# Selective scan: the tiles of all images as one stream, with prologues and tails between tiles

## The chip, the core and the metric

The kernel runs on one core of one Trainium2 chip. The metric is the device time of one execution in microseconds. The core's engines are TensorE (PE in the rows, with PEld for its weight loads), Vector (DVE), Scalar (ACT), GpSimd (POOL) and Sync (SP), which here only issues transfers; sixteen DMA engines move data between memory and SBUF. Each engine runs its own instructions in order, and they wait for each other through semaphores.

## The reference, cut to what matters

Four residual blocks are applied to x of 8 images, 32 x 32 positions, 192 channels: an attention with rotary positions (A), a selective scan (B), an attention with relative positions (C) and a neighbourhood attention (D). Block B, on the group-normalised x:

```python
xz = x @ in_proj_w.T
xh, z = jnp.split(xz, 2, axis=-1)                       # 96 channels each
xc = silu(depthwise_conv3x3(xh, conv_w) + conv_b)
xs = the four reading orders of xc (rows, columns, and both reversed)   # K = 4
x_dbl = jnp.einsum('bkdl,kcd->bkcl', xs, x_proj_w)
dts, Bs, Cs = jnp.split(x_dbl, [R, R + N], axis=2)      # R = 12, N = 16 states
dts = softplus(jnp.einsum('bkrl,kdr->bkdl', dts, dt_projs_w) + dt_projs_b)
def step(h, inp):
    dA = jnp.exp(d_t[..., None] * As)
    h = h * dA + (d_t * u_t)[..., None] * B_t[:, :, None, :]
    y = jnp.einsum('bkcn,bkn->bkc', h, C_t)
y = sum of the four outputs (with the skip Ds * xs), each turned back
y = layernorm(y) * out_norm_g + out_norm_b
return (y * silu(z)) @ out_proj_w.T
```

## The kernel before

The blocks run one after the other, each over all 8 images, with the activations in memory between them; a block starts when the last store of the one before has landed. The change touches block B alone.

In B an image is worked on in 48 tiles: 4 directions times 12 tiles. A tile holds 8 of the 96 channels times 16 states on the 128 partitions, and the 1024 positions along the free axis. A tile takes these steps:

- A DMA loads its 8 rows of dt from memory (`dtd`, rows written earlier from SBUF) into one of four buffers `dts`, each row repeated over 16 partitions. SP issues the even tiles, ACT's queue the odd ones (`load_tile`, `odd_tile`, L1191). A load waits until the scan four tiles earlier (semaphore `h`) has freed the buffer.
- ACT turns it into the decay exp(dt * A) in place (L1370, semaphore `da`).
- TensorE spreads dt*u over the 16 states into one of two PSUM slots of `s2`, in two parts, high and low (`spread_du`, L1226). The spread of tile i+2 waits for the scan of tile i.
- Vector multiplies that by B (`input_term`, L1464) and runs the scan into one of three buffers `hs` (L1475).
- GpSimd multiplies by C (L1516) into one of six buffers `hc`.
- TensorE adds the states up into `px`, three tiles at a time in two halves (`fold`, L1241).

Once per direction come a projection for dt, one for B and one for C on TensorE (`project`, L1212), through the PSUM slot `s1`; the softplus of dt as seven ACT operations and four Vector operations (L1309 to L1330, L1427 to L1442); dt*u on Vector (L1450); its high part on ACT and its low part on Vector (L1455); and the store of dt to memory by SP (L1555). For directions 1 to 3 these are written between the tiles of the direction before. For direction 0 of an image they stand ahead of its tiles.

Once per image there is a prologue (statistics and normalisation, the two input products L1202, the convolution as nine Vector operations L1412 and L1415, two gates) and a tail (sum to SBUF, mean, variance, normalisation, gate, two output products L1289, residual L1504). The code is one function per engine and image, `scan_image_tensor`, `scan_image_scalar`, `scan_image_vector` and `scan_image_pool`, called for image after image; each writes prologue, 48 tiles, tail in that order, so all engines work on one image at a time. `scan_sync` issues the transfers. The order of the work is the order of this code; the constants are `KD` = 4 directions, `NG` = 12 tiles of a direction, `BANDS` = 3, `TILES` = 48, `DTS` = 4, `HSS` = 3, `HCS` = 6.

Of the kernel before, what the change touches and what calls it, by code (L numbers as in the profile page):

```python
# [174 lines left out]
class ScanSignals:  # L175
    def __init__(self, sem, L):
        self.xz_ps = sem(f"{L}_xz_ps")
        self.xh = sem(f"{L}_xh")
        self.z_gate = sem(f"{L}_z_gate")
        self.z_used = sem(f"{L}_z_used")  # L180
        self.u_conv = sem(f"{L}_u_conv")
        self.u_gate = sem(f"{L}_u_gate")
        self.u = sem(f"{L}_u")
        self.dtp_ps = sem(f"{L}_dtp_ps")
        self.mag = sem(f"{L}_mag")
        self.relu = sem(f"{L}_relu")
# [28 lines left out]
def allocate(nc, ctx):  # L215
# [103 lines left out]
    with ExitStack() as conv:  # L319
        m.pad = sb(conv, "pad", [CP, H + 2, W + 2])  # L320

    with ExitStack() as scan:
        m.dts = [sb(scan, f"dts{i}", [P, N]) for i in range(DTS)]
# [843 lines left out]
TILES = KD * NG  # L1167
PER = NG // BANDS
ORDER = [PER * band + v for v in range(PER) for band in range(BANDS)]

# [16 lines left out]
def load_tile(eng, m, b, i):  # L1187

    k, j = divmod(i, NG)
    rows = m.dtd[k % 2, DB * ORDER[j]:DB * (ORDER[j] + 1), :].rearrange("(d o) n -> d o n", o=1)  # L1190
    eng.dma_start(m.dts[i % DTS][:], rows.broadcast_to([DB, NS, N])).then_inc(m.s["B"].dt_in[i % DTS], 16)  # L1191


def scan_image_tensor(nc, pe, m, b):
    s = m.s["B"]
    turn = turns("B", b)
    norm_tensor(nc, pe, m, m.px[0:CP, 1, 0:2 * NC], turn)
    pe.wait_ge(m.i.xn, NC * turn + NC)
    for o in range(2):
        for f in range(NHF):  # L1200
            for kc in range(NC):
                last = nc.tensor.matmul(m.s2[0:CP, o, f * HF:(f + 1) * HF], m.inw[:, kc, o * CP:(o + 1) * CP],  # L1202
                                        m.xn[:, kc, f * HF:(f + 1) * HF], start=kc == 0, stop=kc == NC - 1)
        last.then_inc(s.xz_ps, 1)
    pe.wait_ge(s.u, b + 1)
    for f in range(NHF):
        nc.tensor.matmul(m.px[0:CP, f, :], m.diag[:], m.u[:, f * HF:(f + 1) * HF],
                         start=True, stop=False, skip_group_check=True)

    def project(k, wt, rows, f, ready):  # L1210

        nc.tensor.matmul(m.s1[0:rows, f, :], wt[:, k, :], steps_of(m.u[:], k, f, f + 1),  # L1212
                         start=True, stop=True).then_inc(ready, 1)

    def spread_du(i):

        k, j = divmod(i, NG)
        if j == 0:
            pe.wait_ge(s.du_lo, KD * b + k + 1)
        if i == 1:  # L1220
            pe.wait_ge(s.z_used, b + 1)
        if i >= 2:
            pe.wait_ge(s.h, TILES * b + i - 1)
        for f in range(NHF):
            for part in range(2):
                last = nc.tensor.matmul(m.s2[:, i % 2, f * HF:(f + 1) * HF], m.spread[:, ORDER[j], :],  # L1226
                                        m.duh[k % 2][:, part, f * HF:(f + 1) * HF], start=part == 0, stop=part == 1)
        last.then_inc(s.du_ps, 1)

    def fold(i, f):  # L1230

        pe.wait_ge(s.hc, TILES * b + i + 1)
        for t in range(i - BANDS + 1, i + 1):
            k, j = divmod(t, NG)
# [4 lines left out]
            else:  # L1239
                rhs = hc.rearrange("p (w h) -> p h w", h=H)[:, f * H // 2:(f + 1) * H // 2, :]  # L1240
            last = nc.tensor.matmul(m.px[32 * band:32 * (band + 1), f, :], m.fold[:, v, :], rhs, start=False,  # L1241
                                    stop=t >= TILES - BANDS, skip_group_check=True)
        last.then_inc(s.y, 1)

    for f in range(NHF):
        project(0, m.wdt, CP, f, s.dtp_ps)
    pe.wait_ge(s.dtp_used, NHF * KD * b + NHF)
    for f in range(NHF):
        project(0, m.xbw, P, f, s.brep_ps)
    pe.wait_ge(s.brep, NHF * KD * b + NHF)  # L1250
    for f in range(NHF):
        project(0, m.xcw, P, f, s.crep_ps)
    pe.wait_ge(s.crep, NHF * KD * b + NHF)
    for i in range(2):
        spread_du(i)
    for i in range(TILES):
        k, j = divmod(i, NG)
        f, back = j % 2, NHF * (KD * b + k) + j % 2 + 1
        if k + 1 < KD and j < 2:
            pe.wait_ge(s.crep, back)  # L1260
            project(k + 1, m.wdt, CP, f, s.dtp_ps)
        elif k + 1 < KD and j < 4:
            pe.wait_ge(s.dtp_used, back + NHF)
# [471 lines left out]
```

## Time and profile before

| | |
|---|---|
| median of 3 runs | 8041.63 us (8033.96 to 8047.45) |
| span of the profiled execution | 8047.3 us |
| TensorE busy | 6483.4 us (81%) |
| Vector busy | 5304.1 us (66%) |
| ACT busy | 3265.6 us (41%) |
| GpSimd busy | 1311.1 us (16%) |
| first load of block B issued | 1779.92 us |
| first scan of B begins | 1842.4 us |
| last scan of B begins | 4314.8 us |
| first operation of block C begins | 4351.03 us |

The profile's page gives busy shares over the whole span, which mix blocks with different limits; the lists by line, the windows and the timeline are needed for block B alone. Times in the rows are microseconds from the start of the span; a scan or a matmul that is listed at a time starts there. The clock in the windows is TensorE's granted clock as a share of its upper level of 2.4 GHz, so 0.5 is the lower level, 1.2 GHz. The DMA share in a window is the mean busy share of all sixteen DMA engines.

### The profile page before, as it was taken

The numbers are of one execution on the slowest core, as the hardware profiler recorded it, in microseconds if no ns is written. First come the engines' busy times: TensorE is split into PE (matmuls) and PEld (weight loads), VectorE is DVE, ScalarE is ACT, GpSimd is POOL, SyncE is SP. The second block draws the span as 40 slices with busy tenths as digits, with TensorE's granted clock in tenths as the row PEclk, the third lists the DMA queues.
The fourth block names the chain that finished last, engine by engine and source line by source line (L and its number), as shares of the span: only waits on it lengthen the run. The fifth ranks groups of instructions, "written<-read, shape, count | busy, mean of one in ns | idle before, by whom it ended". The sixth has DMA issues, their size and how long they took to land. (4 is left out here: it accounts for less than half of the span.)

```text
span 8047.3 us, 84058 instructions
## 1 busy us (share of the span) xinstructions
PE 6483.4 (81%) x31128; PEld 2521.5 (31%) x31128; DVE 5304.1 (66%) x5566; ACT 3265.6 (41%) x3578; POOL 1311.1 (16%) x804
## 2 busy tenths in 40 slices
PE   5999999976565665666666999999999998778877
PEld 1222222212222222222222444444444443333333
DVE  5777777767787686787777666666666664444444
ACT  2555555543233233232232444444444444333333
POOL 0111111003343352343432000000000000000001
PEclk8999999996676666766767999999999999889888
DMA  2111111113233242333332111111111100322222
GB/s 69 52 52 51 49 46 52 51 38 97 80 97 89 78 108 76 82 101 83 92 89 79 31 31 33 42 32 33 42 31 32 41 28 26 89 78 82 72 74 65
DMA packets 207236, 497.14 MB, mean 62 GB/s; under 512 B 50470, under 2 KB 55838, under 8 KB 206828
## 3 DMA queue, kind: packets, MB, share of 16 engines
q1 hardware_dynamic: 169963, 371.02, 16.2%
q10 hardware_dynamic: 26112, 100.67, 4.9%
q0 software_dynamic: 10752, 20.08, 0.9%
q8 instruction: 248, 4.06, 0.2%
q14 instruction: 161, 1.31, 0.1%
HBM read 367.20 MB, written 102.38 MB: 58 GB/s over the span
## 5 line engine op out<-in xcount | busy, mean ns | idle before, releaser
L933 DVE TENSOR_REDUCE mx<-ring 128x1 f32<-128x1024 f32 (+1 forms) x1920 | 2171.4, 1138 | 897.2 <-PE ring L678 376.5
L829 ACT ACTIVATE pt<-ring 128x1024 f32<-128x1024 f32 (+1 forms) x1920 | 1868.5, 981 | 2181.5 <-PE ring L704 1060.3
L1516 POOL TENSOR_TENSOR hc<-hs,crep 128x1024 f32<-128x1024 f32 x384 | 957.0, 2492 | 1595.8 <-DVE hs L1475 1542.8
L728 PE MATMUL px<-pt,vo 128*32 128x512 f32 (+3 forms) x8064 | 1188.8, 580 | 7.6 <-ACT pt L829 7.5
L1226 PE MATMUL ring<-duh,spread 96*128 96x512 f32 x1536 | 678.5, 583 | 635.2 <-DVE hs L1475 600.7
L675 PE MATMUL ring<-kb,qb 96*128 96x512 bf16 x3072 | 1076.8, 392 | 118.0 <-ACT pt L829 39.2
L702 PE MATMUL ring<-qb,kb 99*128 99x512 bf16 x3072 | 1071.8, 390 | 26.8 <-DVE mx L933 13.5
L1475 DVE TENSOR_TENSOR_SCAN hs<-dts,ring 128x1024 f32<-128x1024 f32 x384 | 878.0, 2286 | 264.5 <-ACT dts L1370 233.8
L678 PE MATMUL ring<-hot,rq 128*128 128x512 f32 x1536 | 803.4, 582 | 0.0
L704 PE MATMUL ring<-rq,hot 128*128 128x512 f32 x1536 | 800.7, 581 | 0.0
L1226 PEld LDWEIGHTS ring<-duh,spread 96*128 96x128 f32 x1536 | 382.1, 273 | 1198.3 <-DVE hs L1475 1006.2
L1039 POOL DMA_DIRECT2D reciprocals<-rdn x48 | 26.8, 559 | 4005.0 <-DVE rdn L969 4005.0
L1370 ACT ACTIVATE dts<-dts,arow 128x1024 f32<-128x1024 f32 x384 | 437.1, 1144 | 583.6 <-DMA dts<-dt_rows 337.8
L702 PEld LDWEIGHTS ring<-qb,kb 99*128 99x128 bf16 x3072 | 259.4, 97 | 1099.9 <-issue 649.2
L1241 PE MATMUL px<-hc,fold 128*32 128x512 f32 x1536 | 499.1, 1069 | 29.8 <-POOL hc L1516 29.8
L675 PEld LDWEIGHTS ring<-kb,qb 96*128 96x128 bf16 x3072 | 269.2, 98 | 792.7 <-issue 365.2
L1464 DVE TENSOR_TENSOR ring<-ring,brep 128x1024 f32<-128x1024 f32 x384 | 464.9, 1211 | 18.4 <-PE ring L1226 18.4
L918 DVE TENSOR_TENSOR rq<-ring,rq 32x1024 fp32r<-32x1024 f32 x192 | 233.5, 1216 | 328.9 <-ACT rq L816 328.7
L698 PE MATMUL ring<-qs,ks 114*128 114x384 f32 x768 | 230.2, 384 | 175.8 <-DMA qs<-nm 147.9
L678 PEld LDWEIGHTS ring<-hot,rq 128*128 128x128 f32 x1536 | 310.5, 202 | 10.6 <-issue 9.6
L704 PEld LDWEIGHTS ring<-rq,hot 128*128 128x128 f32 x1536 | 310.0, 202 | 0.0
L728 PEld LDWEIGHTS px<-pt,vo 128*32 128x32 f32 x8064 | 180.9, 109 | 388.5 <-issue 336.2
(168 smaller groups left out, 6027.8 us busy)
## 6 DMA issues: line engine op xcount, KB each, us to landing
dts<-dt_rows SPq DMA_DIRECT2D x192, 512.0 KB
dts<-dt_rows ACTq DMA_DIRECT2D x192, 512.0 KB
qk_parts<-part SPq DMA_DIRECT2D x192, 192.0 KB, 2.4
qb<-qk_parts SPq DMA_DIRECT2D x192, 96.0 KB
kb<-qk_parts SPq DMA_DIRECT2D x192, 96.0 KB
ocm<-os SPq DMA_DIRECT2D x576, 32.0 KB
rb<-reciprocals POOLq DMA_DIRECT2D x288, 64.0 KB, 2.6
qb<-qk_parts SPq DMA_DIRECT2D x192, 64.0 KB
```

Of the source, the lines that this page charges most:

```text
L675: last = nc.tensor.matmul(out[:, half], m.qb[u][0:BR, q], m.kb[u][0:BR, half], start=True, stop=L == "A")
L678: last = nc.tensor.matmul(out[:, half], m.rq[u][:, q], m.hot[:, half], start=False, stop=True)
L702: last = nc.tensor.matmul(out[:, half], m.kb[u][:, k], m.qb[u][:, half], start=True, stop=L == "A")
L704: last = nc.tensor.matmul(out[:, half], m.hot[:, k], m.rq[u][:, half], start=False, stop=True)
L728: last = nc.tensor.matmul(m.px[32 * g:32 * g + 32, h % 2, lo - f * HF:hi - f * HF], m.vo[img % 2][:, t, VW * head:VW * head + VC], pt[:, l ...
L829: nc.scalar.activation(pt, ps, ACT.Exp, scale=1.0 if L == "C" else HD ** -0.5).then_inc(s.pt, 1)
L933: nc.vector.tensor_reduce(out, ps, AX.X, ALU.max).then_inc(s.mx_used, 1)
L1226: last = nc.tensor.matmul(m.s2[:, i % 2, f * HF:(f + 1) * HF], m.spread[:, ORDER[j], :], m.duh[k % 2][:, part, f * HF:(f + 1) * HF], start ...
L1241: last = nc.tensor.matmul(m.px[32 * band:32 * (band + 1), f, :], m.fold[:, v, :], rhs, start=False, stop=t >= TILES - BANDS, skip_group_ch ...
L1464: nc.vector.tensor_tensor(m.s2[:, i % 2, :], m.s2[:, i % 2, :], m.brep[k % 2][:], ALU.mult).then_inc(s.bt, 1)
L1475: nc.vector.tensor_tensor_scan(m.hs[i % HSS][:], m.dts[i % DTS][:], m.s2[:, i % 2, :], 0.0, ALU.mult, ALU.add).then_inc(s.h, 1)
L1516: nc.gpsimd.tensor_tensor(m.hc[i % HCS][:], m.hs[i % HSS][:], m.crep[k % 2][:], ALU.mult).then_inc(s.hc, 1)
```

## The change

The per-image functions go. Each engine's program of B becomes one loop over turns (`scan_turns`): 4 directions ahead of the first tile, 32 directions with tiles, 2 behind, each of 12 turns. A turn (g, j) holds tile t = 12g + j, and `scan_place` names what else is due there: `due`, the direction one ahead, whose projections, softplus, dt*u, B, C and dt store fall on fixed turns j; `new`, the next image, whose statistics, normalisation, input products, convolution and gates are laid over the turns of the current image; `old`, the image before, whose sum, normalisation, gate and output products are laid over the first two directions.

Besides: softplus is one ACT operation (Softplus with the bias, read from PSUM, with a table load before and one after); the convolution's nine taps are scaled on ACT, and eight sums follow on GpSimd (`ADDS` places them); dt*u, the product with the inverse deviation and the products of the three gates go to GpSimd; squaring, the affine step and the sum's copy go to ACT. All short TensorE units share the PSUM slot `s1` in one fixed row; `claim` waits until the unit before has been read. SP issues all transfers, those of odd tiles too. Images have three SBUF buffers in place of two, dt and dt*u their own.

```diff
+        m.xs = [m.x[0], m.x[1], sb(scan, "x2", [CP, NC, N])]
         m.dts = [sb(scan, f"dts{i}", [P, N]) for i in range(DTS)]
-        m.zs = sb(scan, "zs", [CP, N])
+        m.zs = [sb(scan, f"zs{i}", [CP, N]) for i in range(2)]
         m.u = sb(scan, "u", [CP, N])
-        m.t0 = sb(scan, "t0", [CP, N])
-        m.t1 = sb(scan, "t1", [CP, N])
-        m.dt = m.xn[:, 0, :]
-        m.du = m.xn[:, 1, :]
+        m.ca = sb(scan, "ca", [CP, N])
+        m.y0 = sb(scan, "y0", [CP, N])
+        m.y1 = sb(scan, "y1", [CP, N])
+        m.dt = sb(scan, "dt", [CP, N])
+        m.du = sb(scan, "du", [CP, N])
...
+ADDS = {(1, 4): 1, (1, 6): 2, (1, 8): 3, (1, 10): 4, (2, 0): 5, (2, 2): 6, (2, 5): 7, (2, 7): 8}
...
+def scan_turns():
+    return [(g, j) for g in range(-KD, DIRS + 2) for j in range(NG)]
+def scan_place(g, j):
+    b, k = divmod(g, KD)
+    due = g + 1 if 0 <= g + 1 < DIRS else None
+    new = b + 1 if 0 <= b + 1 < B else None
+    old = b - 1 if 0 <= b - 1 < B else None
+    return (k, j), NG * g + j, due, new, old
...
+    def claim(unit):
+        kind, of = before.get(unit, (None, 0))
+        if kind == "dt":
+            pe.wait_ge(s.soft, of + 1)
+        if kind == "b":
+            pe.wait_ge(s.brep, of + 1)
...
+    def project(kind, due, wt, rows, ready):
+        claim((kind, due))
+        k = due % KD
+        if kind == "dt" and k == 0:
+            pe.wait_ge(s.u, due // KD + 1)
...
+            spread_du(t + 2)
+        if j == 1 and due is not None:
+            project("dt", due, m.wdt, CP, s.dtp_ps)
+        if at == (0, 2) and new is not None:
+            claim(("sums", new))
+            norm_tensor(nc, pe, m, m.s1[0:CP, 0, 0:2 * NC], turns("B", new))
+        if at == (1, 2) and old is not None:
+            pe.wait_ge(s.yz, old + 1)
+            outer("out0", old, 0)
+        if j == 3 and due is not None:
+            project("b", due, m.xbw, P, s.brep_ps)
+        if at == (0, 4) and old is not None:
+            pe.wait_ge(s.ysb, NHF * (old + 1))
+            average("mean", old, s.mean_ps)
+        if at == (1, 4) and old is not None:
+            outer("out1", old, 1)
+        if j == 5 and due is not None:
+            project("c", due, m.xcw, P, s.crep_ps)
+        if at == (0, 7) and old is not None:
+            pe.wait_ge(s.sq, old + 1)
+            average("var", old, s.var_ps)
+        if at == (0, 9) and new is not None:
+            inner("xh", new, 0, s.xh_ps)
+        if at == (0, 11) and new is not None:
+            inner("z", new, 1, s.z_ps)
+        if t % TILES == 3 and 0 <= t < ALL_TILES:
+            skip(t // TILES)
+        if 4 <= t <= ALL_TILES + 2 and t % BANDS == 1:
+            fold(t // BANDS - 1, 0)
+        if 4 <= t <= ALL_TILES + 2 and t % BANDS == 2:
+            fold(t // BANDS - 1, 1)
...
+    def softplus(due):
+        act.wait_ge(s.dtp_ps, due + 1)
+        if due:
+            act.wait_ge(s.dt_out, 16 * due)
+            act.wait_ge(s.scaled, due)
+        nc.scalar.activation(m.dt[:], s1[0:CP, :], ACT.Softplus, bias=m.dtb[:, due % KD:due % KD + 1]) \
+            .then_inc(s.soft, 1)
+        nc.scalar.preload_act_table_set("natural_log_exp_and_others")
...
+    def copy_b(due):
+        act.wait_ge(s.brep_ps, due + 1)
+        if due >= 2:
+            act.wait_ge(s.bt, NG * (due - 1))
+        nc.scalar.activation(m.brep[due % 2][:], s1, ACT.Copy).then_inc(s.brep, 1)
...
-    def magnitude(k):
-        act.wait_ge(s.dtp_used, NHF * (KD * b + k) + 2)
-        nc.scalar.activation(m.t1[:], m.dt[:], ACT.Abs).then_inc(s.mag, 1)
-        nc.scalar.activation(m.dt[:], m.dt[:], ACT.Relu).then_inc(s.relu, 1)
...
-        nc.scalar.activation(m.t1[:], m.t1[:], ACT.Exp, scale=-1.0).then_inc(s.ex, 1)
...
-        nc.scalar.activation(m.du[:], m.t0[:], ACT.Ln).then_inc(s.ln, 1)
...
+            nc.scalar.activation(out, window, ACT.Identity, bias=m.convb[:, 0:1], scale=m.convw[:, 0:1]) \
+                .then_inc(s.tap, 1)
+        else:
+            nc.scalar.activation(out, window, ACT.Copy, scale=m.convw[:, a:a + 1]).then_inc(s.tap, 1)
...
+    def residual(old, c):
+        x = m.xs[old % 3][:, c, :]
+        dve.wait_ge(s.out_ps, NC * old + c + 1)
+        nc.vector.tensor_tensor(x, s1[0:CP, :], x, ALU.add).then_inc(m.i.x_done, 1)
+    for g, j in scan_turns():
+        at, t, due, new, old = scan_place(g, j)
+        if 0 <= t < ALL_TILES:
+            input_term(t)
+            states(t)
...
+        if j == 9 and due is not None:
+            low_du(due)
+        if at == (1, 3) and old is not None:
+            residual(old, 0)
+        if at == (1, 5) and old is not None:
+            residual(old, 1)
...
-    for a in range(1, 9):
-        nc.vector.drain()
-        last = nc.vector.scalar_tensor_tensor(acc, m.pad[:, a // 3:a // 3 + H, a % 3:a % 3 + W],
-                                              m.convw[:, a:a + 1], acc, ALU.mult, ALU.add)
...
-    def correct(k):
-        dve.wait_ge(s.ln, KD * b + k + 1)
-        dve.wait_ge(s.relu, KD * b + k + 1)
-        nc.vector.scalar_tensor_tensor(m.t0[:], m.t0[:], 1.0, m.t1[:], ALU.subtract, ALU.subtract)
...
+    def scaled(due):
+        k = due % KD
+        pool.wait_ge(s.soft, due + 1)
+        if due:
+            pool.wait_ge(s.du_lo, due)
...
+    def add(new, a):
+        pool.wait_ge(s.tap, TAPS * new + a + 1)
+        if a >= 2:
+            pool.wait_ge(s.conv, (TAPS - 1) * new + a - 1)
+        nc.gpsimd.tensor_tensor(m.ca[:], m.ca[:], (m.y1 if a % 2 else m.y0)[:], ALU.add).then_inc(s.conv, 1)
...
+            readout(t)
+        if j == 4 and due is not None:
+            scaled(due)
+        if at == (0, 9) and old is not None:
+            normal(old)
+        if at == (1, 0) and old is not None:
+            gated(old)
+        if at in ADDS and new is not None:
+            add(new, ADDS[at])
+        if at == (2, 9) and new is not None:
+            gate_u(new)
+        if at == (2, 11) and new is not None:
+            gate_z(new)
...
+    def load_dt(t):
+        g, j = divmod(t, NG)
+        if j == 0:
+            sp.wait_ge(s.dt_out, 16 * (g + 1))
+        if t >= DTS:
+            sp.wait_ge(s.h, t - DTS + 1)
+        rows = m.dtd[g % 2, DB * ORDER[j]:DB * (ORDER[j] + 1), :].rearrange("(d o) n -> d o n", o=1)
+        sp.dma_start(m.dts[t % DTS][:], rows.broadcast_to([DB, NS, N])).then_inc(s.dt_in[t % DTS], 16)
...
+            store_dt(due)
+        if 0 <= t < ALL_TILES:
+            load_dt(t)
+        if at == (1, 10) and old is not None:
+            store(old)
+        if at == (2, 0) and new is not None and 3 <= new + 1 < B:
+            load(new + 1)
...
```

What becomes of the order shows on two engines. On Vector, behind the last tile of image 0 before; the scan is printed as SCALAR_TENSOR_TENSOR hs, the input term as TENSOR_TENSOR ring:

```order
L1475 SCALAR_TENSOR_TENSOR hs<-dts,ring 128x1024
L1489 COPY t<-px 96x1024
L1492 TENSOR_TENSOR t<-t,ring 96x1024
L1494 TENSOR_TENSOR xn<-t 96x1024
L1496 TENSOR_TENSOR t<-t 96x1024
L1498 TENSOR_SCALAR t<-t,lng,lnb 96x1024
L1500 TENSOR_TENSOR xn<-t,zs 96x1024
L1504 TENSOR_TENSOR x<-ring,x 96x1024 x2
L396 BN_STATS gn<-x 96x6 x4
L402 BN_AGGR mv<-gn 96x2 x2
L404 TENSOR_TENSOR gt<-mv 96x2
L406 TENSOR_TENSOR mv<-mv,gt 96x2
```

And on Vector in the changed kernel, in the first direction of image 1 (L413 to L417 and L423 normalise image 2, L1562 centres image 0's output):

```order
L413 COPY gs<-ring 96x4
L415 TENSOR_TENSOR gt<-gs 96x2
L417 TENSOR_TENSOR gv<-gs,gt 96x2
L1541 TENSOR_TENSOR ring<-ring,brep 128x1024
L1549 SCALAR_TENSOR_TENSOR hs<-dts,ring 128x1024
L1541 TENSOR_TENSOR ring<-ring,brep 128x1024
L1549 SCALAR_TENSOR_TENSOR hs<-dts,ring 128x1024
L1562 TENSOR_TENSOR y<-y,ring 96x1024
L1541 TENSOR_TENSOR ring<-ring,brep 128x1024
L1549 SCALAR_TENSOR_TENSOR hs<-dts,ring 128x1024
L423 TENSOR_SCALAR xn<-x,gs,gr 96x1024 x2
```

The tail of one image and the normalisation of another now stand between the tiles of a third.

On SP's queue before, from the last direction of image 0 into image 1 (six loads for twelve tiles; the others stand on ACT's queue):

```order
L1555 DMA dt_rows<-xn 96x1024
L1191 DMA dts<-dt_rows 128x1x1024 x6
L390 DMA x_B<-x 96x2x1024
L384 DMA x<-x_A 96x2x1024
L1555 DMA dt_rows<-xn 96x1024
```

And on SP's queue in the changed kernel, in the middle of the stream:

```order
L1692 DMA dt_rows<-dt 96x1024
L1702 DMA dts<-dt_rows 128x1x1024 x3
L1685 DMA x_B<-x 96x2x1024
L1702 DMA dts<-dt_rows 128x1x1024 x2
L1680 DMA x<-x_A 96x2x1024
L1702 DMA dts<-dt_rows 128x1x1024 x7
L1692 DMA dt_rows<-dt 96x1024
```

All twelve loads of a direction stand on this queue, the dt store of the next direction stands four loads ahead of its use, and an image's store and load stand among the tile loads.

## Rows read from the trace of the kernel before

**Rows 1.** The page's slices, 40 of 201 us: Vector's busy tenths, TensorE's clock.

```profile
DVE  5777777767787686787777666666666664444444
PEclk8999999996676666766767999999999999889888
```

**Rows 2.** Scans by line (count: min/median/max ns, first and last start): all, images 0, 1.

```profile
L1475 DVE TENSOR_TENSOR_SCAN hs<-dts,ring x384: 2285/2287/2290, 1842.4 to 4314.8; 128x1024 f32<-128x1024 f32 x192
L1475 DVE TENSOR_TENSOR_SCAN hs<-dts,ring x48: 2285/2287/2289, 1842.4 to 2072.7; 128x1024 f32<-128x1024 f32 x48
L1475 DVE TENSOR_TENSOR_SCAN hs<-dts,ring x48: 2285/2286/2290, 2161.2 to 2388.6; 128x1024 f32<-128x1024 f32 x48
```

**Rows 3.** Timeline (start, us, engine, line, operation): where block B starts, where C starts.

```profile
1779.92 5.42 SPq L384 DMA_DIRECT2D x<-x_A  x2
...
4351.03 1.52 DVE L868 MEMSET vo<- 128x1752 f32 x1 [4.76 <-DMA x_B<-x]
```

**Rows 4.** By line on Vector: the input term, dt*u, its low part.

```profile
L1464 DVE TENSOR_TENSOR ring<-ring,brep x384: 1202/1208/1233, 1837.0 to 4313.5; 128x1024 f32<-128x1024 f32 x192
L1450 DVE TENSOR_TENSOR xn<-xn,u x32: 1220/3760/4101, 1831.1 to 4248.5; 96x1024 f32<-96x1024 f32 x32
L1455 DVE TENSOR_TENSOR duh<-xn,duh x32: 1194/1196/1223, 1833.5 to 4259.6; 96x1024 fp32r<-96x1024 f32 x32
```

**Rows 5.** Timeline of ACT near image 0's end: first and last of six decays.

```profile
2039.87 1.15 ACT L1370 ACTIVATE dts<-dts,arow 128x1024 f32<-128x1024 f32 x1 [3.02 <-DMA dts<-dt_rows]
...
2060.89 1.16 ACT L1370 ACTIVATE dts<-dts,arow 128x1024 f32<-128x1024 f32 x1 [3.00 <-DMA dts<-dt_rows]
```

**Rows 6.** Windows: us, busy PE PEld DVE ACT POOL, PEclk, DMA share, GB/s.

```profile
2028.00:2070.00 42.00, 31.82 (x99) 11.50 (x102) 39.40 (x24) 12.05 (x11) 28.13 (x12) 0.81 0.51 132
1842.40:2075.00 232.60, 160.10 (x398) 57.72 (x398) 204.86 (x113) 80.61 (x83) 117.17 (x47) 0.69 0.42 109
2104.00:2115.00 11.00, 4.76 (x7) 1.91 (x8) 5.28 (x18) 0.50 (x2) 0.00 (x0) 0.57 0.52 144
2466.00:2470.00 4.00, 0.01 (x1) 0.04 (x1) 2.63 (x3) 1.53 (x2) 0.00 (x0) 0.50 0.33 98
```

**Rows 7.** Timeline of TensorE: spread, fold and projection, each at both clocks.

```profile
2048.99 2.07 PE L1226 MATMUL ring<-duh,spread 96*128 96x512 f32 x4 [2.31 <-DVE hs L1475]
...
2041.99 1.20 PE L1226 MATMUL ring<-duh,spread 96*128 96x512 f32 x4 [1.31 <-DVE hs L1475]
...
2050.99 2.26 PE L1241 MATMUL px<-hc,fold 128*32 128x512 f32 x6
...
2039.62 1.06 PE L1241 MATMUL px<-hc,fold 128*32 128x512 f32 x6
...
2144.71 3.78 PE L1212 MATMUL ring<-u,xcw 96*128 96x512 f32 x4 [4.14 <-ACT brep L1335]
...
2138.59 1.98 PE L1212 MATMUL ring<-u,xbw 96*128 96x512 f32 x4 [0.77 <-ACT xn L1309]
```

**Rows 8.** By line: GpSimd's readout, its 96x1024 product in block A, ACT's table load.

```profile
L1516 POOL TENSOR_TENSOR hc<-hs,crep x384: 2337/2375/3337, 1844.9 to 4317.2; 128x1024 f32<-128x1024 f32 x192
L1052 POOL TENSOR_TENSOR ocm<-ocm,rb x24: 2329/2352/2374, 355.3 to 8031.6; 96x1024 f32<-96x1024 f32 x24
L1304 ACT ACT_TABLE_LOAD  x8: 1283/1283/1283, 1812.6 to 4048.9; - x8
```

**Rows 9.** Timeline of image 0's prologue: convolution, softplus, dt store, tile loads, first decay.

```profile
1800.77 10.76 DVE L1415 SCALAR_TENSOR_TENSOR t<-pad,convw,t 96x1024 f32<-96x1024 f32 x8
...
1819.20 0.68 ACT L1309 ACTIVATE xn<-ring,dtb 96x512 f32<-96x512 f32 x1 [5.28 <-PE ring L1212]
...
1831.07 0.31 SPq L1555 DMA_DIRECT2D dt_rows<-xn  x1
...
1834.05 1.35 SPq L1191 DMA_DIRECT2D dts<-dt_rows  x2
...
1841.16 1.15 ACT L1370 ACTIVATE dts<-dts,arow 128x1024 f32<-128x1024 f32 x1 [7.72 <-DMA dts<-dt_rows]
```

More of the change, by code:

```diff
@@ new lines, in scan_tensor, with inner @@
+def scan_tensor(nc, pe, m):
+    s = m.s["B"]
+    begin(pe, m, "B")
+    units = front_units()
+    before = {unit: units[i - 1] for i, unit in enumerate(units) if i}
+    def claim(unit):
[4 more added lines that the diff above has]
+            pe.wait_ge(s.brep, of + 1)
+        if kind == "c":
+            pe.wait_ge(s.crep, of + 1)
+        if kind == "sums":
+            pe.wait_ge(m.i.sums_used, turns("B", of) + 1)
+        if kind == "mean":
+            pe.wait_ge(s.cen, of + 1)
+        if kind == "var":
+            pe.wait_ge(s.var_ln, of + 1)
+        if kind == "xh":
+            pe.wait_ge(s.xh, of + 1)
+        if kind == "z":
+            pe.wait_ge(s.z_raw, of + 1)
+        if kind == "out0":
+            pe.wait_ge(m.i.x_done, NC * turns("B", of) + 1)
+        if kind == "out1":
+            pe.wait_ge(m.i.x_done, NC * turns("B", of) + 2)
+    def project(kind, due, wt, rows, ready):
[3 more added lines that the diff above has]
+            pe.wait_ge(s.u, due // KD + 1)
+        for f in range(NHF):
+            last = nc.tensor.matmul(m.s1[0:rows, f, :], wt[:, k, :], steps_of(m.u[:], k, f, f + 1),
+                                    start=True, stop=True)
+        last.then_inc(ready, 1)
+    def inner(kind, new, o, ready):
+        claim((kind, new))
+        pe.wait_ge(m.i.xn, NC * (turns("B", new) + 1))
@@ L1210, in project, with average @@
[L1210 to L1217, printed above, removed]
-        if j == 0:
[L1219 to L1223, printed above, removed]
+        last.then_inc(ready, 1)
+    def average(kind, old, ready):
+        claim((kind, old))
+        for f in range(NHF):
+            last = nc.tensor.matmul(m.s1[0:CP, f, :], m.mean[:], m.y0[:, f * HF:(f + 1) * HF], start=True, stop=True)
+        last.then_inc(ready, 1)
@@ new lines, in outer, with skip @@
+    def outer(kind, old, c):
+        claim((kind, old))
+        for f in range(NHF):
+            last = nc.tensor.matmul(m.s1[0:CP, f, :], m.outw[:, c * CP:(c + 1) * CP], m.y0[:, f * HF:(f + 1) * HF],
+                                    start=True, stop=True)
+        last.then_inc(s.out_ps, 1)
+    def skip(b):
+        pe.wait_ge(s.u, b + 1)
+        if b:
+            pe.wait_ge(s.ysb, NHF * b)
+        for f in range(NHF):
+            nc.tensor.matmul(m.px[0:CP, f, :], m.diag[:], m.u[:, f * HF:(f + 1) * HF],
+                             start=True, stop=False, skip_group_check=True)
@@ L1228, in spread_du, with fold @@
         last.then_inc(s.du_ps, 1)
[L1230 to L1234, printed above, removed]
+    def fold(group, f):
+        pe.wait_ge(s.hc, BANDS * (group + 1))
+        for t in range(BANDS * group, BANDS * (group + 1)):
+            g, j = divmod(t, NG)
+            k = g % KD
             v, band = divmod(j, BANDS)
```

517 lines of the change are left out of this document (246 added, 271 removed).

## The prediction

> **What bounds the kernel now.** I read the page's slices first, then the bounds of the selective-scan stage, then inside it one image: its tile phase and the gap behind it.
>
> The slices show one part in which Vector is near eight tenths and TensorE's granted clock sinks to six or seven tenths [rows 1]; that is stage B, the only stage the change touches. It runs from its first image load at 1779.9 to 4351.0, when stage C starts behind the last store [rows 3]: 2571 us of the profiled 8047.3. The first scan starts at 1842.4, so the prologue takes 62.5 us; the last scan ends at 4317.1, so the tail takes 33.9. In between, image 0's 48 scans run from 1842.4 to 2075.0 and image 1's from 2161.2 to 2390.9 [rows 2]: a tile phase of about 231 us and 86 us without a scan. With eight equal phases (1848), the seven gaps are 4317.1 - 1842.4 - 1848 = 627 us, 89.5 each. The gap is one image's tail and the next one's prologue, a chain through all engines in which Vector, GpSimd and the tile loads mostly stand.
>
> Inside a tile phase two things press. Vector is busy 204.9 of 232.6 us [rows 6]: 48 x (1.21 + 2.29) = 168 us are input terms and scans [rows 2, 4], the rest mostly the softplus arithmetic and dt*u, inflated where GpSimd runs: dt*u takes 1.22 us at least and 3.76 in the median [rows 4]. And the loads: at the end of image 0 six decays, each started by its load landing, begin 4.20 us apart, (2060.89 - 2039.87)/5 [rows 5], although Vector needs only 3.50 a tile. In that stretch the DMA engines are busy 0.51 of the time, moving 132 GB/s [rows 6], and image 0's whole phase averages 0.42 and 109. A steady 0.51 under a backlog reads as half of the sixteen engines: a tile load repeats each of 8 rows 16 times. The Trainium skill, "DMA: Bandwidth & Descriptors", section "Rules for kernel authors", says the slowest dimension of an access pattern limits how many engines one DMA uses, which would make it 8 here; the trace's 0.51 agrees.
>
> **The change, part by part.** Tiles as one stream: the seven gaps go, as scans of the next image follow directly. What is late next is the larger of four sums per image.
>
> (a) Loads. The pattern of a tile load is unchanged, so its price stays. 524,288 bytes at 132 GB/s are 3.97 us; the spaced decays say 4.20; I take 4.1, midway, since both come from the same stretch. Before, half of the loads went through ACT's queue, now all through SP's. If the same eight engines serve both queues, that costs nothing; the same 0.51 with both queues at work is the sign. SP now also puts the dt stores, image loads and image stores between tile loads. A store and a load of an image together take 11 us x 0.52 = 5.7 us of engine time, a dt store 4 x 0.33 = 1.3 [rows 6]; all sixteen engines share these, so the eight are held as long. Per image: 48 x 4.1 + 5.7 + 4 x 1.3 = 208 us.
>
> (b) Vector. 168 + 4 x 1.2 (the low part of dt*u, which stays, [rows 4]) + 5.3 (statistics and part of the normalisation, [rows 6]) + three 96x1024 operations at 1.2 + about 1.5 for the rest = 183 us. The scan, with one operand in PSUM, takes 2285 to 2290 ns whatever GpSimd does [rows 2]. The low part and the normalisation read SBUF alone and may be held up: each by up to 4.1 - 1.2 = 2.9 us, six times, which gives 200 at worst. The Trainium skill, "GPSIMD Engine Reference", section "Specifications", says GpSimd shares its SBUF interface with Vector instructions that have two SBUF inputs or run in a fast mode; it speaks against giving GpSimd taps, but by it scans and input terms stay untouched, and Vector's sum would be the same 183 to 200.
>
> (c) TensorE, at full clock: 48 x (1.20 spread + 2/3 x 1.06 fold) = 92, twelve projections at 1.98 = 24, x and z at 4 each, five smaller units at 2: 134 us. At half clock the same rows give 48 x (2.07 + 2/3 x 2.26) + 12 x 3.78 + 15 + 19 = 251 us [rows 7]. The granted clock in image 0's phase is 0.69 [rows 6], near 134 / 0.69 = 194.
>
> (d) GpSimd: 48 x 2.4 readouts + 16 others (four dt*u, eight tap sums, four products) at 2.35 = 153 us [rows 8]. Half of the dt*u read transposed, which no row prices; from 2.35 to twice that adds at most 5. ACT: 82 operations at no more than 1.15 [rows 5] and ten table loads at 1.28 [rows 8] = 107 us. Softplus as one operation is not in the trace: below by one such pass (1.15), above by the sequence it replaces, from 1819.2 to 1831.1, 11.9 us [rows 9]; since every 96x1024 row of ACT is one pass, I take 1.15. At the upper end ACT would have 107 + 4 x 10.7 = 150, still under 208. A gain beyond the 1.15 is excluded, as the pass over the data stays.
>
> So the loads lead: 208 against Vector's 183 to 200. Where the loads pace, a wait elsewhere is free while loads are queued. Load t+4 waits for scan t's buffer; in the loaded state scan t ends some 3.8 us behind its landing (decay 1.15, scan 2.29, hand-overs), three loads are then queued (12.3 us), and the next needs 2 to 3 us from issue to flow, so work may be some 6 us late before the DMA engines idle.
>
> The changed order spends that cover at the head of each image. TensorE's one PSUM slot s1 passes from unit to unit, each claim waiting for the reader of the last. At (0,3) projection and skip stand behind a spread, at (0,9) and (0,11) the x and z products, and the next tiles' spreads queue behind them. At half clock the z product (7.6) and a fold (2.26) put the spread about 9 us late, 3 beyond the cover; at full clock nothing is late. At (1,3) Vector waits for the first output product with the tiles queued behind it, some 3 us, within the cover. I charge 2 us an image, 16 in all; the range takes 0 to 10 an image.
>
> The first prologue isn't hidden. The convolution changes from 11.6 us on Vector [rows 9] to eight dependent GpSimd sums at 2.35 behind two taps and z's copy, about 24: +13. The softplus chain of 11.9 becomes 1.15: -10.7. GpSimd's product with the gate adds 1.1. From the dt store to the first decay 10 us passed [rows 9]; that stays. 62.5 + 4 = about 67 us. The last tail gets two GpSimd operations for Vector ones (+2.3) and a second output product that waits for the first to be read (+2 to 3): 39 us.
>
> **The sum.** After the first tile, 383 loads x 4.1 = 1570; 31 dt stores x 1.3 and 12 image transfers x 2.85 within the stream = 75; late work 16: 1661. Stage: 67 + 1661 + 39 = 1767, against 2571: 804 less, and 7243 in place of 8047.3. The runs' median, 8041.6, lies 5.7 below the profiled execution, so I say 7240.
>
> **Rivals.** *Late work at the image heads.* The s1 chain costs 10 to 25 us an image beyond its cover: 80 to 200, less the 16 charged: 7300 to 7425. For it: granted clocks of 0.57 and 0.69 where TensorE is busy under seven tenths of the time [rows 6]. Against: there its busy share would near one, and in the attention slices it then has eight or nine tenths of the clock [rows 1].
>
> *TensorE becomes the bound.* If the clock stays at its lower level, 251 us an image: 8 x 251 + 106 = 2114, a gain of 457: 7585. The measured 0.69 speaks against it.
>
> *Vector paces.* If the loads run nearer 3.5 us (eight engines faster with one queue), 183 to 200 an image: 1464 to 1600 + 106, a gain of 865 to 1001: 7040 to 7175. Against: the 4.20 spacing.
>
> *Slower than before: one queue doesn't overlap its loads.* From a load's issue at 1834.05 to its decay at 1841.16 pass 7.1 us [rows 9]. If on one queue each load began only when the last had landed: 384 x 7.1 + 106 = 2832, 261 more: 8300. This decides from (2571 - 106) / 384 = 6.4 us a tile. Against: SP issued two loads within 1.35 us at the image's start [rows 9], so it doesn't wait for landings itself.
>
> *It doesn't do what it says:* some wait ties the stream to image boundaries, the gaps stay, and only the softplus work leaves Vector, 231 - 208 = 23 us in eight phases: about 7860.
>
> **How the numbers follow.** Load-paced 0.60; late heads 0.15; Vector-paced 0.10; TensorE-bound 0.09; serial loads 0.02; gaps stay 0.04. The likeliest gives 7240, itself from 7174 (3.97 a tile, nothing late) to 7340 (4.20, 10 us late an image). The range reaches over most of the late heads and half of the Vector case: 7110 to 7430, leaving out about 0.2. A difference of 0.2% is about what a measurement of this kernel can tell from none. Faster by more: 0.97, as every case but serial loads is, with a little off for the unknown; within 0.2%: 0.01; slower: 0.02.
>
> **What would show it.** Right: no gap between images in the list of scans; scans of one stage in about 1661 us; decays waiting for landings at 4.1 to 4.2 us; the DMA share at 0.51 or above throughout; GpSimd busy some 153 us an image. Wrong: Vector's waits ended by TensorE at the head of every image (late heads); TensorE above nine tenths at a low clock (its bound); decays hardly waiting and a DMA share under 0.5 with Vector full (Vector paces); pauses between loads (serial). A Softplus above 1.2 us would falsify its price but move little.

## The result, and the profile after

The changed kernel takes 7204.1 us (median of 4 runs, 7184.0 to 7213.7) against 8042.6 (8034.0 to 8047.5) beside it: a ratio of 0.8954, with a 95% interval of 0.8939 to 0.8969. The forecast was 7240. The profiled execution spans 7207.4 us, 839.9 less than before.

The page's slices of the kernel after, 40 of 180 us (against [rows 1]); then the scans by line (count, min/median/max ns, first and last start, against [rows 2]); then the timeline rows that bound the stage (against [rows 3]):

```profile
DVE  5777777875698999898666666666666663444444
POOL 0101100110677777776200000000000000000000
PEclk9999999999788888888799999999999997999888
DMA  2111111111455555555211110111111002222221
```

```profile
L1549 DVE TENSOR_TENSOR_SCAN hs<-dts,ring x384: 2286/2287/2298, 1855.9 to 3466.5; 128x1024 f32<-128x1024 f32 x192
```

```profile
1784.72 0.32 SPq L1680 DMA_DIRECT2D x<-x_A  x1
...
3505.80 1.52 DVE L870 MEMSET vo<- 128x1752 f32 x1 [4.75 <-DMA x_B<-x]
```

Stage B is one plateau, the tenth to the twentieth slice, where thirteen slices rose and fell: from 1784.72 to 3505.80 it takes 1721.1 us where it took 2571.1, so it gives 850.0; the rest of the kernel takes 10.1 more in this execution. First load to first scan is 71.1 us, first scan to the end of the last 1612.9, and 37.0 follow.

That stream as a window (us, busy PE PEld DVE ACT POOL, PEclk, DMA share, GB/s; against the second line of [rows 6]), what Vector waited for in it (total us, times, longest), and what ACT waited for:

```profile
1855.87:3468.76 1612.89, 1286.33 (x3695) 454.90 (x3694) 1463.88 (x910) 784.96 (x730) 1209.33 (x498) 0.87 0.51 138
```

```profile
DVE hs L1549 <- ACT dts L1386: 37.4, 50, 1.7
DVE x L1568 <- PE ring L1298: 34.0, 7, 5.4
DVE ring L1541 <- PE ring L1320: 20.8, 22, 1.9
DVE y L1562 <- PE ring L1291: 20.8, 7, 3.5
...
ACT dts L1386 <- DMA dts<-dt_rows: 491.9, 205, 7.4
```

Vector works 1463.9 of 1612.9 us, 183.0 an image. Of the 149 it stands, 37 are for a decay (a tile whose load came late), 55 for TensorE's output sums and mean at the image heads, 21 for a spread; the rest lies mostly in gaps of under 0.15 us between its instructions. ACT is late for Vector only where its own long wait for a load outlasts the scan before: 492 us of ACT's waits on loads become 37 of Vector's.

The new rows by line: Softplus with its table load, and the low part of dt*u, which Vector kept (against the third of [rows 4]):

```profile
L1395 ACT ACT_TABLE_LOAD  x32: 1283/1283/1283, 1835.2 to 3387.4; - x32
L1395 ACT ACTIVATE dt<-ring,dtb x32: 1110/1112/1137, 1839.3 to 3392.2; 96x1024 f32<-96x1024 f32 x32
L1555 DVE TENSOR_TENSOR duh<-du,duh x32: 1195/1196/6947, 1851.2 to 3417.8; 96x1024 fp32r<-96x1024 f32 x32
```

The mean time from one scan's start to the next, by tile of a direction, worked out from the starts in the timeline (before and "softplus alone", the third group below, over all images; after over images 1 to 6):

```
tile                        0    1    2    3    4    5    6    7    8    9   10   11
before, direction 1       5.0  3.9  7.2  3.6  8.0  8.4  7.0  3.5  4.6  3.5  3.5  3.5
softplus alone, dir. 1    3.5  6.7  3.5  5.7  3.5  5.5  4.6  3.5  4.6  3.5  3.5  3.5
after, direction 1        3.6  3.5  4.6  9.9  3.5  4.6  3.5  3.5  3.5  8.1  3.5  3.5
before, direction 3       3.5  3.5  3.5  3.5  3.5  3.8  4.2  4.1  3.7  3.5  3.5   -
after, direction 3        3.5  3.6  3.5  3.6  3.5  3.5  3.5  4.6  4.0  4.7  3.6  4.0
```

3.5 is Vector's input term and scan back to back (1.21 + 2.29). Most tiles run at that, with bumps at fixed places. Intervals near 4.1, the price of a load in the prediction, are seen in few tiles, in the late ones of direction 3.

### The profile page after: what moved, and what is told of

Same layout as the page of the kernel before. It is cut to its first block, busy times and chain, and to the rows that moved or that the text cites. A ratio compares the mean times of both kernels' runs of the same rounds, so it can differ in the third digit from the quotient of the medians.

```text
span 7207.4 us, 83714 instructions
## 1 busy us (share of the span) xinstructions
PE 6196.4 (86%) x31128; PEld 2413.1 (33%) x31128; DVE 4848.8 (67%) x5250; ACT 3284.9 (46%) x3498; POOL 1597.0 (22%) x932
## 4 chain that ended last, share of the span: by engine, by line
issue 41%; DMA 4%; PE 3%; POOL 2%; DVE 1%; SPq 1%; ACT 0%; DVEq 0%; POOLq 0%; ACTq 0%
DMA reciprocals<-rdn 2%; DMA rb<-reciprocals 1%; POOL rb L1049 1%; PE ring L603 1%; POOL ocn L1054 1%; PE px L730 1%; POOL ocm L1054 0%; PE ring L677 0%; SPq L1112 0%; PE ring L654 0%; PE ring L704 0%; PE ring L680 0%; DMA qs<-nm 0%; PE ring L706 0%; PE ring L637 0%
## 5 line engine op out<-in xcount | busy, mean ns | idle before, releaser
L1609 POOL TENSOR_TENSOR hc<-hs,crep 128x1024 f32<-128x1024 f32 x384 | 931.2, 2432 | 416.7 <-DVE hs L1549 217.3
L1549 DVE TENSOR_TENSOR_SCAN hs<-dts,ring 128x1024 f32<-128x1024 f32 x384 | 878.1, 2287 | 70.5 <-ACT dts L1386 37.4
L1320 PE MATMUL ring<-duh,spread 96*128 96x512 f32 x1536 | 520.4, 465 | 307.0 <-DVE hs L1549 299.6
L1320 PEld LDWEIGHTS ring<-duh,spread 96*128 96x128 f32 x1536 | 292.3, 211 | 800.6 <-DVE hs L1549 438.3
L1541 DVE TENSOR_TENSOR ring<-ring,brep 128x1024 f32<-128x1024 f32 x384 | 464.9, 1211 | 23.4 <-PE ring L1320 23.1
L1336 PE MATMUL px<-hc,fold 128*32 128x512 f32 x1536 | 439.2, 940 | 4.5 <-POOL hc L1609 4.5
```

The costliest lines, as they stand in the source:

```text
L1320: last = nc.tensor.matmul(m.s2[:, t % 2, f * HF:(f + 1) * HF], m.spread[:, ORDER[j], :], m.duh[g % 2][:, part, f * HF:(f + 1) * HF], start ...
L1541: nc.vector.tensor_tensor(m.s2[:, t % 2, :], m.s2[:, t % 2, :], m.brep[g % 2][:], ALU.mult).then_inc(s.bt, 1)
L1549: nc.vector.tensor_tensor_scan(m.hs[t % HSS][:], m.dts[t % DTS][:], m.s2[:, t % 2, :], 0.0, ALU.mult, ALU.add).then_inc(s.h, 1)
L1609: nc.gpsimd.tensor_tensor(m.hc[t % HCS][:], m.hs[t % HSS][:], m.crep[g % 2][:], ALU.mult).then_inc(s.hc, 1)
```

## The experiments

Two theories stood after this reading. **L**: the loads pace the stream, as the prediction had it. **V**: Vector's program, with its waits, paces it, and the loads only just keep up. For the kernel after and every kernel built on it, the window from its first scan to the end of its last, in us, with Vector's work, its idle time and the parts of that by what it waited for (decay: a load came late; outputs and mean: TensorE's results in the tail of an image):

| kernel | median us | ratio to before, 95% | stream | Vector busy | idle | decay | spread | outputs, mean |
|---|---|---|---|---|---|---|---|---|
| after | 7204.1 | 0.8954, 0.8939 to 0.8969 | 1612.9 | 1463.9 | 149 | 37 | 21 | 55 |
| e1_sixteen | 7177.8 | 0.8924, 0.8904 to 0.8944 | 1585.6 | 1460.5 | 125 | 16 | 20 | 53 |
| e2_half | 7148.5 | 0.8885, 0.8862 to 0.8907 | 1559.5 | 1249.7 | 310 | 174 | 50 | 54 |
| e3_both | 7056.3 | 0.8776, 0.8756 to 0.8797 | 1475.0 | 1285.3 | 190 | 32 | 49 | 57 |
| e4_lowpool | 7150.5 | 0.8901, 0.8871 to 0.8931 | 1556.0 | 1382.0 | 174 | 38 | 43 | 46 |
| e5_duvec | 7194.6 | 0.8947, 0.8934 to 0.8960 | 1613.0 | 1493.7 | 119 | 30 | 17 | 37 |
| e6_actq | 7183.4 | 0.8939, 0.8924 to 0.8954 | 1599.1 | 1462.5 | 137 | 27 | 24 | 51 |
| e8_addvec | 7192.4 | 0.8943, 0.8930 to 0.8956 | 1622.0 | 1481.2 | 141 | 28 | 10 | 55 |
| e9_low16 | 7128.6 | 0.8863, 0.8849 to 0.8877 | 1548.0 | 1380.1 | 168 | 15 | 54 | 46 |
| e10_slots | 7133.8 | 0.8870, 0.8853 to 0.8888 | 1545.6 | 1380.4 | 165 | 22 | 94 | 0 |
| e11_early | 7138.5 | 0.8874, 0.8858 to 0.8889 | 1563.3 | 1379.1 | 184 | 27 | 78 | 0 |

### Loads lighter, Vector lighter, both

```diff
-rows = m.dtd[...].rearrange("(d o) n -> d o n", o=1); rows.broadcast_to([DB, NS, N])
+rows = m.dtd[...].rearrange("(o d) n -> o d n", o=1); rows.broadcast_to([NS, DB, N])
 (and the constants that name a lane, in the same order)
```

> The kernel after, with the 128 lanes of a tile in another order: state-major instead of row-major, so that a tile's load of dt is 16 copies of 8 rows instead of 8 rows each copied 16 times in a row. Bytes and instructions are the same. In the trace of the kernel after the DMA engines are busy 0.51 of the stream, which is eight of the sixteen. Theory L (the loads pace the stream, as the prediction said): if the new order spreads a load over all sixteen engines, the stream falls to what Vector needs, 384 x 3.5 us + some 90 us of waits a pass, so the kernel takes 7020 to 7130. Theory V (Vector, with the waits of its own program order, paces, and the loads only just keep up): a gain of 0 to 40 us, 7165 to 7205. If the order does not spread the loads, the DMA share stays at 0.5 and both expect 7200.

```diff
-nc.vector.tensor_tensor(m.s2[:, t % 2, :], m.s2[:, t % 2, :], m.brep[g % 2][:], ALU.mult)
+nc.vector.tensor_tensor(m.s2[:, t % 2, 0:HF], m.s2[:, t % 2, 0:HF], m.brep[g % 2][:, 0:HF], ALU.mult)
```

> The kernel after; Vector's product of the spread dt*u with B runs over 512 of the 1024 positions (the second half of the product is left out), which takes some 0.6 us of Vector from each of 384 tiles, 230 us in all, and nothing from the loads. Theory L: 0 to 30 us, 7175 to 7205. Theory V: Vector gives way until the loads are next, at 384 x 3.9 us plus the other transfers, about 1570 instead of 1613: a gain of 40 to 70 us and idle time of Vector and ACT on the loads, 7130 to 7165.

The third kernel has both diffs.

> Both edits at once (the product with B over the first half alone, and the lanes state-major). If each alone gives little and both together give much, the two resources stand side by side: Theory V then expects the stream to end on what is next, TensorE (1302 us busy of 1638) or GpSimd (1212): 6900 to 7050. Theory L expects the same as for the lanes alone, less what Vector's lighter tile gives: 6880 to 7000. If the lanes do not spread the loads, it repeats the run with the half product.

The new lane order does spread a load. The page's packet line of after, then of e1_sixteen, and a window of each (columns as above), the last a burst of e1_sixteen:

```profile
DMA packets 207232, 497.13 MB, mean 69 GB/s; under 512 B 50469, under 2 KB 55837, under 8 KB 206827
2000.00:2800.00 800.00, 646.04 (x1845) 227.28 (x1846) 723.85 (x456) 394.97 (x369) 603.10 (x250) 0.87 0.51 140
```

```profile
DMA packets 210304, 497.14 MB, mean 69 GB/s; under 512 B 53541, under 2 KB 58909, under 8 KB 209899
2332.00:2336.00 4.00, 3.43 (x12) 0.89 (x11) 3.91 (x4) 3.15 (x4) 4.00 (x3) 1.00 1.01 350
```

The extra 3072 small packets are 8 for each of 384 loads, and in a burst the engines now reach a share of 1.01 and 350 GB/s. The trace thus agrees with the page that the prediction drew on, the Trainium skill, "DMA: Bandwidth & Descriptors", section "Rules for kernel authors", on how many engines a pattern uses. Yet the time gives 26 us, too little for the two intervals to part; in the trace the stream gives 27 and Vector's waits for decays 21.5. L fails by its own number (7020 to 7130 expected). The lighter product alone gives 56 us although 214 of Vector's work are gone, for now the loads end the waits. Waits of Vector in e2_half, then in e3_both:

```profile
DVE hs L1549 <- ACT dts L1386: 173.7, 137, 3.6
DVE ring L1541 <- PE ring L1320: 49.5, 48, 3.5
```

```profile
DVE hs L1549 <- ACT dts L1386: 31.6, 30, 2.3
DVE ring L1541 <- PE ring L1320: 48.8, 56, 2.1
```

Together the two give 148 us where 26 + 56 = 82 would be the sum; 7056 is 6 us above V's range. L fails here too (6880 to 7000 expected). So V fits these three runs better than L, with the loads right behind it: the stream is 1612.9 with both limits, 1585.6 with the loads spread and 1559.5 with Vector lightened, and Vector's lighter tiles pay nearly in full only once the loads run ahead.

### Instructions moved between Vector, GpSimd and the queues

The low part of dt*u to GpSimd:

```diff
-# scan_vector, j == 9:  nc.vector.tensor_tensor(m.duh[due % 2][:, 1, :], m.du[:], ..., ALU.subtract)
+# scan_pool,   j == 9:  nc.gpsimd.tensor_tensor(m.duh[due % 2][:, 1, :], m.du[:], ..., ALU.subtract)
```

> The kernel after, with the low part of dt*u (32 times, mean 2.8 us on Vector, 1.2 at best and 6.9 at worst) subtracted on GpSimd instead. Vector loses 90 us of work; GpSimd gets 32 x about 2.35 us, 75 us of some 400 idle. Theory V: a gain of 50 to 90 us, 7115 to 7155. Theory L: 0 to 20 us, 7185 to 7205. A rival of both: the slow subtractions are slow because GpSimd works beside them, and more GpSimd work slows Vector's other instructions by as much: no change.

54 us faster, at the lower end of V's range; L and the rival fail. Vector loses 82 us of work and gets 25 of idle time back, mostly at the spreads, which now wait for a later low part.

The opposite moves, dt*u back on Vector (`scaled` called in scan_vector instead of scan_pool, j == 4), and the eight tap sums back on Vector (`add` likewise, at the same tiles):

> The kernel after with dt*u back on Vector, at the same place of the stream (tile 4 of a direction): 32 more instructions there, of 1.2 us alone and up to 3 us beside GpSimd; GpSimd loses 32 x 2.68. Theory V (Vector's in-order program paces): 20 to 100 us slower, 7225 to 7305. Theory L (the loads pace): 0 to 20 us, 7205 to 7225, since the loads are as before.

> The kernel after with the tap sums of the convolution (64) back on Vector, at the same tiles: Vector gets 64 x 1.2 us = 77 us at the least and up to 64 x 2.8 = 180, GpSimd loses 64 x 2.39; Vector's low parts (mean 2.8) should come near 1.2 again, 50 us back. Theory V: 25 to 130 us slower, 7230 to 7335. Theory L: 0 to 20 us slower.

No difference is shown: 10 and 12 us faster in the median with overlapping intervals, the stage at 1720.8 and 1720.3 against 1721.1. That is a miss of V in both, and what L expected at its lower end (0 to 20 us slower): by these two runs alone L would stand. The low part by line in e8_addvec shows why the sums cost Vector little:

```profile
L1555 DVE TENSOR_TENSOR duh<-du,duh x32: 1194/1196/1220, 1837.2 to 3408.6; 96x1024 fp32r<-96x1024 f32 x32
```

Without the tap sums on GpSimd no low part takes over 1.22 us, where the 31 of the stream averaged 2.86. Vector's work grows by 17 us only, and the first prologue falls from 71.1 to 61.4. With dt*u back, Vector works 30 us more and stands 30 less. So Vector's busy time alone does not set the pace; V has to be read as Vector's program together with its waits, and those can take up added work. Neither move to GpSimd bought anything here by itself; both undone at once was not tried.

Every second tile load back on ACT's queue (`nc.scalar.dma_start` behind the decays of even tiles):

> The kernel after with every second tile's load issued from ACT's queue again, as in the kernel before; the other half stays on SP. Both theories: 7185 to 7225, no change, since neither the bytes nor Vector's program differ. What would speak against both: over 25 us either way, which would make the queue that issues a load part of the price.

7183, 2 us under the range expected: the intervals of e6_actq and of after overlap, so no difference is shown; ACT then waits 112 us for scans in front of its loads, and it costs nothing.

### One part alone, and the rate in the kernel before

```diff
-# raw_dt, magnitude, exponent, logarithm on ACT; correct, tail, floor, softplus on Vector
+nc.scalar.activation(m.dt[:], flat(m.s1[0:CP, :, :]), ACT.Softplus, bias=m.dtb[:, k:k + 1])
+nc.scalar.preload_act_table_set("natural_log_exp_and_others")
```

> The kernel before with one part of the change alone: softplus as one operation (and without the three corrections on Vector); images stay apart. Each of eight heads is shorter by the eleven-instruction chain from the convolution's end to the store of dt, 11.9 us, against 3 to 4 us: 64 to 72 us. If the loads paced the tiles of before, that is all: 7970 to 7980. If Vector paced them, the four removed Vector operations of 24 directions count too, 24 x 4 x 1.2 = 115 us: 7855 to 7870.

7739.9 us, a ratio of 0.9625 (0.9611 to 0.9639): 303 us, far over both. The expectation was wrong in the durations: I took 1.2 us for each removed Vector operation. Three of the four by line in the kernel before (busy us, mean ns):

```profile
L1437 DVE SCALAR_TENSOR_TENSOR xn<-t,xn 96x1024 f32<-96x1024 f32 x32 | 92.7, 2896 | 2.9
L1432 DVE TENSOR_TENSOR xn<-xn,t 96x1024 f32<-96x1024 f32 x32 | 87.4, 2730 | 2.7 <-issue 0.4
L1442 DVE TENSOR_TENSOR xn<-xn 96x1024 f32<-96x1024 f32 x32 | 39.1, 1222 | 2.4
```

With L1427 (38.5) they are 258 us, and dt*u falls from 102.7 to 50.5 besides: 310 of Vector's time, and the stage falls by 311.5 (to 2259.6). From the first scan to the end of the last, Vector's busy time falls by 305.5 and its idle time stays (580.6, then 581.6), so in sum the gain is the work that left Vector. An image's scans, first to last, take 199 us instead of 229, and a gap 82 instead of 91, with the same loads on the same queues. So in the kernel before, too, most tiles were not at the loads' pace: the bumps at tiles 4 to 6 shrink with these operations.

The half product in the kernel before asks the same directly:

> The kernel before with Vector's product of the spread dt*u with B over 512 of the 1024 positions (the second half of the product is left out): 0.53 us off Vector per tile, 204 us in all, nothing off the loads. The prediction took the tiles of before as paced by loads at 4.1 us: then 0 to 30 us. If Vector paces the tiles there too: 120 to 200 us, 7840 to 7925.

7927 us, 0.9856 (0.9839 to 0.9873): 116 us, 2 us short of V's range and far outside L's. Vector's waits for decays in its tile phases, before and then with the half product:

```profile
DVE hs L1475 <- ACT dts L1370: 233.8, 109, 9.4
```

```profile
DVE hs L1475 <- ACT dts L1370: 326.3, 139, 9.9
```

Of 205 us taken from Vector, 92 came back as waits for decays. Both limits were at work: Vector where it had extra work, loads elsewhere.

### A faster version

The low part on GpSimd, which helped, and the lanes, whose 26 us were not clear of noise, together:

> The kernel after with two edits that each gave something: the lanes state-major (loads over all DMA engines, -26 us alone) and the low part of dt*u on GpSimd (-54 us alone). Where Vector paces and the loads come right behind it, both together give at least the sum, 7110 to 7130, as the half product and the lanes together gave 148 where they gave 56 and 26 alone. Theory L (the loads pace): the low part is worth nothing and the lanes gave all, 7165 to 7180.

7128.6 us, a ratio of 0.8863 (0.8849 to 0.8877): 1.0% under the changed kernel, intervals apart, and the fastest kernel here that leaves nothing out. Its gain of 75 is about the sum (80), not more: here Vector keeps its full product. The interval overlaps that of e4_lowpool (0.8871 to 0.8931), so the times do not show that the lanes added to it.

```diff
-centered at (0, 5), residuals at (1, 3) and (1, 5)
+centered at (0, 6), residuals at (1, 4) and (1, 6)
```

> The kernel before this one, and the three tail steps of an image that Vector waits longest for are put later: the centering from tile 5 to tile 6 of direction 0, the two residual additions from tiles 3 and 5 to tiles 4 and 6 of direction 1. In the kernel after, Vector idles 53 us for the first residual's sums and 30 us for the mean. Theory V, with the order of Vector's program as part of the price: 30 to 60 us off, 7050 to 7095. If the waits only come back at the next instruction (the tiles behind them find their inputs no earlier): 0 to 10 us.

No gain: the case in which the wait comes back at the next instruction. Vector's waits in e9_low16, then in e10_slots:

```profile
DVE ring L1541 <- PE ring L1320: 54.1, 42, 3.8
DVE x L1562 <- PE ring L1298: 28.9, 6, 5.4
DVE y L1556 <- PE ring L1291: 17.2, 7, 4.0
```

```profile
DVE ring L1541 <- PE ring L1320: 94.2, 62, 3.9
DVE hs L1549 <- ACT dts L1386: 21.9, 23, 1.8
```

The 46 us for outputs and mean are gone, and the spreads' waits are 40 longer: TensorE issues in order, and the spread of the next tile stands behind the same sums.

```diff
-high part (ACT) at tile 8, low part (GpSimd) at tile 9
+high part (ACT) at tile 6, low part (GpSimd) at tile 7
```

> The kernel before this one with dt*u's high part (ACT) at tile 6 instead of 8 and its low part (GpSimd) at tile 7 instead of 9. With the low part on GpSimd, Vector's product with B waited 100 us on the spread, where it was 22 in the kernel after. If that wait is for the low part: 20 to 60 us off. If it is for the high part's or the low part's buffer or for TensorE itself: no change, or slower where ACT now waits for dt*u in front of a decay.

No gain either. What TensorE's spreads wait for in e9_low16 is the low part:

```profile
PE ring L1320 <- POOL duh L1617: 118.1, 28, 7.3
```

Put earlier, it shortens direction 1's last interval from 7.2 (e10_slots) to 3.8, but GpSimd's readouts come later, and Vector waits 45 us for their buffers where it waited 13. What bounds this version singly stays open: Vector 1380, TensorE 1287 and GpSimd 1255 us busy of 1548 pass work to each other in a fixed order.

## Why the prediction was right, and where it was not

**The gaps.** Right: no image boundary is left in the list of scans, and the next image starts at Vector's pace. With softplus alone, seven gaps of 82 us are left; their loss and small differences at both ends make up the other 538.5 us of the stage (2259.6 to 1721.1). That is a difference of two runs: no run has the stream without the new softplus. The softplus part, 311.5, was never priced by itself; the rival in which only it leaves Vector had 23 us an image, and the run has 39 (311.5 / 8, heads and tails included).

**Loads lead (the step that failed).** The term was 208 us an image at 4.1 a tile. Its rows are true but local: six decays of one image's last tiles, where the loads did end the waits [rows 5], and e1_sixteen, e2_half and e12_beforehalf contradict it as the pace of the stream: Vector's program with its waits, at 201.6 an image, of which 4.7 are waits for decays, set it, and the loads came right behind. In e2_half, with Vector idle for 310 us, the whole stream is 1559.5, where the prediction's loads and other transfers alone make 1570 + 75 = 1645. So that sum was at least 86 us too large, some 11 an image, or 0.22 a load if the 75 stand. As the spacing in a backlog 4.1 is right: the last tiles of direction 3 in e2_half, whose scans wait for loads, start 4.1 apart. It does not hold for the whole stream.

Two signs that the prediction named for its case came all the same: a DMA share of 0.51, and ACT waiting 492 us for loads. They could not tell the theories apart. With the loads spread in e1_sixteen the share over the stream is 0.54, and ACT's waits reach Vector for 37 us only.

**Vector.** 183 an image without hold-ups was forecast and 183.0 measured, the low part's hold-ups included. What was missing is its waits, 149 / 8 = 18.6. The sum 201.6 lies 6 under the loads' 208, and that nearness is why the time came out within 36 us: 46 too much for the stage, and 10 us elsewhere the other way. That is in part luck: the number was better than its reason. The rival that Vector paces had the chance 0.10 and ended at 7175, since it had hold-ups but no wait in it; its own sign, a DMA share under 0.5, did not come.

**Late work.** 16 us were charged since a wait is free while loads are queued. Where Vector paces there is no such cover: outputs, mean and spreads cost 76 us. The sign of the late heads came, Vector's waits ended by TensorE at the head of each of seven images, but for outputs and mean it is 55 us, under 8 an image, where the rival had 10 to 25.

**The rest.** TensorE is busy 161 us an image at a clock of 0.87, between the two sums, and no bound. GpSimd has 151 (153 forecast), ACT 98 (107). Softplus takes 1.112 us (1.15), with a table load of 1.283 on either side. Prologue 71.1 for 67, tail 37.0 for 39; of the convolution's +13, e8_addvec shows 9.7 as the price of the sums on GpSimd. One queue for all loads costs nothing that the runs show (e6_actq).

**GpSimd beside Vector.** As the prediction read it, scan and input term keep their 2287 and 1211 ns while the low part, with both inputs in SBUF, is held up. The Trainium skill, "GPSIMD Engine Reference", section "Specifications", states that contention, and e8_addvec's 1.196 us against a mean of 2.86 agrees. The worst single one was not 2.9 us over, as forecast, but 5.8; the last section shows which ones are held up.

## What to carry to other kernels

Before a spacing is taken as a rate, list the intervals by position in the loop: an average of 4.8 or a stretch of 4.2 can be a floor of 3.5 with bumps, and the bumps have names. Where two resources come out within a tenth of each other, add the in-order waits to the one and try each edit alone and both together; a gain larger than the sum shows that they stand side by side. Price an instruction that leaves an engine at what it took there (2.9 us beside GpSimd, not 1.2 alone), and one that moves to GpSimd at what it does to the Vector instructions that stay.

## What the hardware showed that was not expected

A Vector subtraction of 96x1024 from SBUF takes 1.196 us, and up to 6.947 beside GpSimd. Which it is depends on who starts first. In the kernel after, 14 of the 32 low parts start while a GpSimd product or sum is under way and take 4.6 to 6.95 us; the other 18 start with GpSimd idle and take 1.2. In the timelines of Vector and GpSimd one low part starts beside a row of GpSimd instructions without a pause, waits for more than one of them, and takes 4.69 us:

```profile
2351.01 4.69 DVE L1555 TENSOR_TENSOR duh<-du,duh 96x1024 fp32r<-96x1024 f32 x1
```

```profile
2347.51 4.81 POOL L1609 TENSOR_TENSOR hc<-hs,crep 128x1024 f32<-128x1024 f32 x2
2352.28 2.34 POOL L1638 TENSOR_TENSOR ca<-ca,y 96x1024 f32<-96x1024 f32 x1
2354.58 3.32 POOL L1609 TENSOR_TENSOR hc<-hs,crep 128x1024 f32<-128x1024 f32 x1
```

Another starts 0.16 us ahead of a GpSimd product, and there the product is the one that takes longer, 3.25 us instead of some 2.4 (GpSimd's spans in the profile are rough):

```profile
1898.02 1.20 DVE L1555 TENSOR_TENSOR duh<-du,duh 96x1024 fp32r<-96x1024 f32 x1
```

```profile
1898.18 3.25 POOL L1609 TENSOR_TENSOR hc<-hs,crep 128x1024 f32<-128x1024 f32 x1 [1.12 <-DVE hs L1549]
```

In e8_addvec no low part starts while GpSimd is at work, and none takes over 1.22 us. The kernel before has the same split: its dt*u takes 3.4 to 4.1 us the 24 times that a GpSimd product is under way, and 1.22 the other 8.

And loads that can use all sixteen engines (350 GB/s in a burst against some 140 on the mean) hardly shorten the stream, as they are asked for at Vector's pace: between 2000 and 2800 us e1_sixteen moves 141 GB/s on the mean, the kernel after 140.
